# Contracting all 96 staged key rows, with a block of zeros, when the latents are turned token-major

## The chip, the cores and the metric

The kernel runs on one core of one Trainium2 chip. The metric is the device time of one execution in microseconds (us). The kernel before takes 785.53 us, the median of three runs (784.25 to 786.36). Five engines work beside each other: TensorE (PE in the profile; PEld are its weight loads), VectorE (DVE), ScalarE (ACT), GpSimd (POOL) and the queue that issues DMAs (SP). They are tied together by semaphores only.

## The reference

A macaron block on an input of 16 sequences of 512 tokens with 128 features: half a feed-forward layer, attention, half a feed-forward layer, each on a layer norm with a residual. The attention has 16 heads of 64, and keys and values come from one latent of 32 numbers per token:

```python
q_blhd = jnp.einsum('bld,dhk->blhk', x_bld, Wq)
latent_bll = jnp.einsum('bld,dc->blc', x_bld, Wkv_down)
k_blhd = jnp.einsum('blc,chk->blhk', latent_bll, Wk_up)
v_blhd = jnp.einsum('blc,chk->blhk', latent_bll, Wv_up)
attn = jnp.einsum('bqhd,bkhd->bhqk', q_blhd, k_blhd) / jnp.sqrt(HD)      # causal mask, softmax
y_blhd = jnp.einsum('bhqk,bkhd->bqhd', attn, v_blhd)
return jnp.einsum('bqhd,hdo->bqo', y_blhd, Wout)
```

The feed-forward layer is one product with an int4-quantised matrix plus a rank-16 product. The output is 16 x 512 x 128 in float32.

## The kernel before, in words

The products with `Wk_up` and `Wv_up` are folded into the query and output weights at the start, so that scores are taken between folded queries of 32 numbers and the latents themselves, and the probabilities weigh the latents themselves. The matmuls on scores run in float32r, a one-pass form. To keep accuracy, every number is split into a high and a low part. `keys_staged` holds the latents of a sequence feature-major, [96, 512], in three blocks of 32 rows: high, low, high. The queries are stacked in the same way.

The work is a software pipeline over sequences. A round (`one_round`, t = -2 to 16) has 44 steps u, and in one round four sequences are in four stages: sequence t+2 goes through its front (`prep`: norm, feed-forward, keys, queries, latents), sequence t+1 has its row maxima taken (`top`), sequence t its scores, exponentials and weighted sums (`attend`), and sequence t-1 its output product and second feed-forward (`end`). Which piece stands at which step is in tables of numbers (`FRONT_AT`, `MAX_AT`, `TAIL_AT` and so on). Each engine walks through the steps in order, and waits on semaphores.

The names that matter here, with their lines in the kernel before:

- `front_unit` (L993) issues the front on TensorE. Its last unit, `LATENT_UNIT`, is the one touched (L1033 to L1037): four matmuls, one for each 128 tokens, take a 128-token piece of `keys_staged` as weights and the constant `pair_sum` as the moving operand. `pair_sum` is two identity blocks on top of each other, so that high and low are added and the result is the latents token-major, 128 tokens by 32. ACT copies it to `lat_staged` (L798). In the steady rounds this unit stands at step 41 of 44, between the scores of steps 41 (L912) and 42 (L916).
- `score` (L893) takes the scores, in L912 (two matmuls of 256 columns) or L916 (one of up to 512). Before each the engine waits until ACT has taken the exponentials of the score before the last (L748, into `first_probs` or `later_probs`), since the scores have two PSUM banks.
- `max_unit` (L966, the matmuls in L988) and DVE's L1243 find the row maxima of the next sequence.
- `tail_unit` at step 43 (L1095) is the second feed-forward product. DVE closes it in L1331, and only then may `front_unit` of the next round's step 1 (L1018) use the same bank.
- The maxima of the first eight heads go through a DMA on SP (`place_max`, L451, `q_stack<-max_t`) into the query stack. Step 0 of the next round, its first score, waits for its landing (L900). In SP's queue this DMA stands behind the twelve DMAs of `stack_queries(0)` (L419), which wait for the low part of the queries at step 31 (`q_low`, L1350).
- `split_keys` (L1198), on DVE in the opening, makes `pair_sum`.

Of the kernel before, what the change touches and what calls it, by code (L numbers as in the profile page):

```python
# [5 lines left out]
F32 = mybir.dt.float32  # L6
F32R = mybir.dt.float32r
# [4 lines left out]
P = 128  # L12
B, L, D = 16, 512, 128
H, HD, LD = 16, 64, 32
# [7 lines left out]
KS = 3 * LD  # L22
# [84 lines left out]
def wait_batch(eng, sem, t, off, per, k):  # L107

    if t * per + off * per + k > 0:
        eng.wait_ge(sem, t * per + off * per + k)  # L110


def nth(par):

    return DMA // 2, DMA - DMA // 2 * par
# [94 lines left out]
def macaron_block(nc, x, wq, wkv_down, wk_up, wv_up, wout, ffn_w, ffn_bias, ffn_a, ffn_b, out):  # L210
    ctx = ExitStack()
    with ctx:
        def sb(name, shape, dt=F32):
            return ctx.enter_context(nc.sbuf_tensor(name, shape, dt))
# [24 lines left out]
        query_low = sb("query_low", [P, H // 2, 2, LD], F32R)  # L239
        wkv_high = sb("wkv_high", [P, KS], F32R)  # L240
        wkv_low = sb("wkv_low", [P, KS], F32R)
        pair_sum = sb("pair_sum", [2 * LD, LD], F32R)
        w_out = sb("w_out", [P, G, D])
        w_ffn = sb("w_ffn", [P, D])
        absmax = sb("absmax", [P, 4])
# [24 lines left out]
        keys_staged = sb("keys_staged", [KS, L], F32R)  # L270
# [117 lines left out]
        def is_first(t):  # L388

            return t == -2  # L390


        def low_by_pool(t):

            return t == -1

        def front_bank(t, u):
            own = (score0, score1, y_bank, den_bank)
            return own[u - QUERY_UNIT] if is_first(t) and QUERY_UNIT <= u < QUERY_UNIT + G else aux
# [425 lines left out]
        def _(pe):  # L825

            def warm(n):

                for _ in range(n):
                    nc.tensor.matmul(den_bank[:, 0:P], ones[:], ones[:], start=True, stop=True)  # L830
# [12 lines left out]
            def centre_weights():  # L843

                warm(WARM[2])
                pe.wait_ge(w_dve, 3)
                pe.wait_ge(const_made, 6)
                nc.tensor.matmul(score1[:, 0:D], centering[:], quant[:, 1], start=True, stop=True).then_inc(w_pe, 1)
# [40 lines left out]
            def one_round(t, par):  # L889
# [103 lines left out]
                def front_unit(u):  # L993
                    bank = front_bank(t, u)
                    if is_first(t) and u == 1:
                        centre_weights()
                        warm(WARM[3])
                        pe.wait_ge(w_dve, 4)
                    if is_first(t) and u == KEYS_UNIT:
                        pe.wait_ge(w_dve, 5)  # L1000
                    if is_first(t) and QUERY_UNIT <= u < QUERY_UNIT + G:
                        pe.wait_ge(w_dve, 6 + (u - QUERY_UNIT) // 2)
                        pe.wait_ge(f_free, KEYS_UNIT)
                    else:
                        wait_batch(pe, f_free, t, 2, F_UNITS, u)
                    if low_by_pool(t) and KEYS_UNIT <= u <= LATENT_UNIT:
                        pe.wait_ge(low_made, 2 if u == LATENT_UNIT else 1)
                    if end:
                        turns = sum(at <= front_at[u] for at in (PROJECT_AT[-1], *TAIL_AT))
                        wait_batch(pe, t_free, t, -1, T_UNITS, turns)  # L1010
                    if u in (0, 2):
                        if u == 0:
                            wait_batch(pe, x_loaded[par], t, 2, *nth(par))
                        for i in range(TT):
                            if u == 2:
                                wait_batch(pe, f_normed, t, 2, TT, i + 1)
                            of = xn[:, i, :] if u else x_in[:, par, i, :]
                            last = nc.tensor.transpose(bank[:, i * P:(i + 1) * P], of, identity[:])  # L1018
                    elif u == 1:
                        for i in range(TT):  # L1020
                            last = nc.tensor.matmul(bank[:, i * D:(i + 1) * D], x_t[:, i * P:(i + 1) * P], w_ffn[:],  # L1021
                                                    start=True, stop=True)
                    elif u < LATENT_UNIT:
                        if u == KEYS_UNIT:
                            out, high, low = bank[0:KS, :], wkv_high[:], wkv_low[:]
                        else:
                            out, g = bank[:], u - QUERY_UNIT
                            high, low = (w[:, 2 * g:2 * (g + 1)].rearrange("p j e c -> p (j e c)")
                                         for w in (query_high, query_low))
                        nc.tensor.matmul(out, low, x_high[:], start=True, stop=False)  # L1030
                        nc.tensor.matmul(out, high, x_high[:], start=False, stop=False)  # L1031
                        last = nc.tensor.matmul(out, high, x_low[:], start=False, stop=True)  # L1032
                    else:  # L1033
                        for i in range(TT):
                            last = nc.tensor.matmul(bank[:, i * LD:(i + 1) * LD], keys_staged[0:2 * LD, i * P:(i + 1) * P],  # L1035
                                                    pair_sum[:], start=True, stop=True)
                    last.then_inc(f_full, 1)  # L1037

# [60 lines left out]
                for u in range(SCORES):  # L1099
# [22 lines left out]
                    if prep and u in front_at:  # L1122
                        if t == -1 and u == front_at[0]:
                            pe.wait_ge(f_free, LATENT_UNIT)
                            keep_awake(AWAKE)
                        if is_first(t) and u == front_at[LATENT_UNIT]:
                            transpose_values()
                        front_unit(front_at.index(u))
                        if is_first(t) and u == front_at[LATENT_UNIT]:
                            value_products()  # L1130
# [10 lines left out]
        def _(dve):  # L1141
# [5 lines left out]
            def link(ins):  # L1147
                chain[0] += 1
                ins.then_inc(w_chain, 1)
                dve.wait_ge(w_chain, chain[0])  # L1150
# [6 lines left out]
            for i in range(TT):  # L1157
                last = nc.vector.bn_stats(f_stats[:, 0, i, :], x_in[:, 0, i, :])
            last.then_inc(f_dve, 1)
            dve.wait_ge(f_dve, 1)  # L1160
            for i in range(TT):
                last = nc.vector.bn_aggr(f_mv[:, 0, i, :], f_stats[:, 0, i, :])
# [35 lines left out]
            def split_keys():  # L1198

                dve.wait_ge(wkv_loaded, 3 * DMA)  # L1200
                dve.wait_ge(const_made, 5)
                nc.vector.tensor_copy(pair_sum[0:LD], identity[0:LD, 0:LD])
                nc.vector.tensor_copy(pair_sum[LD:2 * LD], identity[LD:2 * LD, LD:2 * LD])
                kv = wkv3[:].rearrange("p r c -> p (r c)")
                link(nc.vector.tensor_copy(wkv_high[:], kv))
                nc.vector.tensor_tensor(wkv_low[:], kv, wkv_high[:].bitcast(F32), ALU.subtract).then_inc(w_dve, 1)

            def one_round(t, par):
# [101 lines left out]
                for u in range(SCORES):  # L1310
# [55 lines left out]
                    if is_first(t) and u == stats_at:  # L1366
                        split_keys()
                        keep_queries(0)
# [43 lines left out]
```

## Time and profile before

| what | value |
|---|---|
| median of three runs | 785.53 us (784.25 to 786.36) |
| profiled execution, span | 781.8 us |
| PE busy | 765.0 us, 98% of the span |
| PEld busy | 590.5 us, 76% |
| DVE busy | 623.4 us, 80% |
| ACT busy | 509.2 us, 65% |
| POOL busy | 650.0 us, 83% |
| granted TensorE clock, mean | 0.989 |

The page gives the profiled execution by its span, from the first to the last instruction; the device time of a run also holds what lies around it, so that the median stands 3.7 us above the span. The busy time of PE is that of matmuls whose ends are modelled, and which overlap each other: 98% busy does not say that the engine never waits. Where it waited is better seen in the starts of the weight loads (PEld), since a load that is held back starts late.

### The profile page before, as it was taken

How to read it: one execution, taken by the hardware profiler on the slowest of the kernel's cores; microseconds unless marked ns; L12 is line 12 of the kernel's file. 1: busy time of each engine (PE TensorE's matmuls, PEld its weight loads, DVE VectorE, ACT ScalarE, POOL GpSimd, SP SyncE). 2: the span in 40 equal slices, each digit the busy share in tenths (PEclk: the TensorE clock that was granted, in tenths of full speed). 3: DMA queues.
4: the chain of work that ended last, by engine and by line, in shares of the span. 5: the costliest groups of instructions: out<-in, count | busy, mean ns of one | idle time of the engine just before them, and what ended most of it. 6: DMA issues, size and time to landing. Idle time of an engine off the chain costs nothing.

```text
span 781.8 us, 20714 instructions
## 1 busy us (share of the span) xinstructions
PE 765.0 (98%) x7632; PEld 590.5 (76%) x7632; DVE 623.4 (80%) x1982; ACT 509.2 (65%) x995; POOL 650.0 (83%) x449
## 2 busy tenths in 40 slices
PE   7899999999999999999999999999999999999997
PEld 6697778787787878778787877778777777867665
DVE  4698888888888788788878879887887889776635
ACT  6367775766676576667767666776766676655670
POOL 5546798898888989898898989889898988888892
PEclk8799999999999999999999999999999999999999
DMA  5746371625537262543726164463616345360101
GB/s 119 174 114 159 70 170 30 158 66 123 131 83 169 45 149 62 134 120 82 171 59 150 47 147 107 93 161 73 137 52 149 96 110 131 79 147 3 30 1 42
DMA packets 81141, 80.99 MB, mean 104 GB/s; under 512 B 16064, under 2 KB 68560, under 8 KB 81040
## 3 DMA queue, kind: packets, MB, share of 16 engines
q1 hardware_dynamic: 80480, 78.47, 43.2%
q10 hardware_dynamic: 560, 1.20, 0.6%
q8 instruction: 61, 1.00, 0.5%
q14 instruction: 40, 0.33, 0.1%
HBM read 9.90 MB, written 8.39 MB: 23 GB/s over the span
## 4 chain that ended last, share of the span: by engine, by line
PE 91%; DVE 3%; ACT 2%; POOL 1%; issue 1%; SPq 1%; DMA 0%; DVEq 0%; POOLq 0%; ACTq 0%
PE bank L952 18%; PE bank L988 17%; PE bank L916 15%; PE bank L912 9%; PE bank L925 8%; PE bank L1079 7%; PE bank L1030 2%; PE bank L1032 2%; PE bank L1031 2%; PE bank L1018 2%; PE bank L1021 2%; PE bank L1095 2%; SPq L419 1%; PE bank L1035 1%; PE bank L1092 1%
## 5 line engine op out<-in xcount | busy, mean ns | idle before, releaser
L1243 DVE TENSOR_REDUCE strip_max<-bank 128x8 f32<-128x512 f32 (+1 forms) x384 | 254.2, 683 | 50.9 <-PE bank L988 50.2
L748 ACT ACTIVATE later_probs<-bank 128x512 f32<-128x512 f32 x384 | 216.2, 601 | 67.5 <-PE bank L916 41.3
L748 ACT ACTIVATE first_probs<-bank 128x384 f32<-128x384 f32 (+1 forms) x320 | 157.5, 513 | 134.9 <-PE bank L916 70.1
L625 POOL TENSOR_TENSOR totals<-totals,later_probs 128x1024 f32<-128x1024 f32 x124 | 227.5, 1834 | 12.5 <-POOL totals L625 0.4
L625 POOL TENSOR_TENSOR totals<-first_probs,later_probs 128x1536 f32<-128x1536 f32 x62 | 215.6, 3478 | 26.0 <-ACT later_probs L748 26.0
L988 PE MATMUL bank<-keys,q_stack 118*128 118x512 f32 (+7 forms) x1024 | 215.1, 303 | 1.5 <-DMA q_stack<-q_high 0.7
L916 PE MATMUL bank<-q_stack,keys 119*128 119x384 f32 (+1 forms) x448 | 185.3, 422 | 2.4 <-ACT later_probs L748 1.3
L988 PEld LDWEIGHTS bank<-keys,q_stack 118*128 118x128 f32 x1024 | 177.0, 191 | 12.5 <-DVE maxima L1243 1.1
L1243 DVE TENSOR_REDUCE maxima<-bank 128x1 f32<-128x512 f32 (+1 forms) x192 | 128.2, 681 | 2.2 <-PE bank L988 2.0
L916 PEld LDWEIGHTS bank<-q_stack,keys 119*128 119x128 f32 x448 | 82.7, 188 | 45.3 <-ACT first_probs L748 16.2
L912 PE MATMUL bank<-q_stack,keys 119*128 119x256 f32 x512 | 114.0, 304 | 0.6 <-DMA q_stack<-max_t 0.4
L912 PEld LDWEIGHTS bank<-q_stack,keys 119*128 119x128 f32 x512 | 82.4, 189 | 30.7 <-ACT later_probs L748 17.2
L952 PE MATMUL bank<-later_probs,lat 128*32 128x384 f32 (+2 forms) x1536 | 99.8, 383 | 0.0
L632 POOL TENSOR_TENSOR y_norm<-y_sb,y_norm 128x512 f32<-128x512 f32 x60 | 76.6, 1288 | 15.5 <-DVE y_norm L1278 15.5
L952 PEld LDWEIGHTS bank<-later_probs,lat 128*32 128x32 f32 x1536 | 43.1, 109 | 53.5 <-issue 35.0
L1079 PE MATMUL bank<-w_out,y_norm 128*128 128x128 f32 x512 | 69.1, 278 | 1.3 <-POOL y_norm L614 1.3
L1079 PEld LDWEIGHTS bank<-w_out,y_norm 128*128 128x128 f32 x512 | 63.1, 191 | 5.7 <-issue 3.8
L952 PE MATMUL bank<-first_probs,lat 128*32 128x512 f32 x512 | 66.7, 592 | 0.3 <-ACT y_sb L754 0.2
L1278 DVE STREAM_SHUFFLE y_norm<-den_inv 128x128 f32<-128x128 f32 x240 | 54.2, 308 | 0.5
L925 PE MATMUL bank<-totals,row_ones 128*32 128x128 f32 x1512 | 50.2, 273 | 0.0
L754 ACT ACTIVATE y_sb<-bank 128x512 f32<-128x512 f32 x64 | 38.4, 601 | 16.9 <-PE bank L952 16.9
L1350 DVE TENSOR_TENSOR q_low<-bank,q_high 128x512 fp32r<-128x512 f32 x60 | 41.0, 684 | 9.5 <-ACT q_high L782 9.5
(156 smaller groups left out, 911.4 us busy)
## 6 DMA issues: line engine op xcount, KB each, us to landing
q_stack<-q_high SPq DMA_DIRECT2D x252, 128.0 KB, 2.4
q_stack<-q_low SPq DMA_DIRECT2D x128, 128.0 KB, 2.4
x_in<-in_L_attn_x_bld_dram SPq DMA_DIRECT2D x16, 256.0 KB, 3.2
out_dram<-x SPq DMA_DIRECT2D x16, 256.0 KB, 3.3
x_back<-out_dram SPq DMA_DIRECT2D x16, 256.0 KB, 2.9
out_dram<-x2b SPq DMA_DIRECT2D x15, 256.0 KB, 2.3
keys<-keys_staged SPq DMA_DIRECT2D x16, 192.0 KB, 2.9
keys<-keys_staged SPq DMA_DIRECT2D x32, 96.0 KB, 2.8
```

The source lines that it names most:

```text
L625: nc.gpsimd.tensor_tensor(total, first_probs[g % 2][:, :, P:] if j == 1 else total, probs_of(g, j)[:], ALU.add).then_inc(added, 1)
L632: nc.gpsimd.tensor_tensor(y_norm[:, g, :], y_sb[:, g, :], y_norm[:, g, :], ALU.mult).then_inc(y_normed, 1)
L748: nc.scalar.activation(out, score_bank(t, u)[:, 0:heads * cols].rearrange("p (e q) -> p e q", e=heads), ACT.Exp).then_inc(exp_done, 1)
L912: last = nc.tensor.matmul(out, strips(par, KM, OWN[w]), q_stack[par][:, pair:pair + HG, w, of, :], start=True, stop=True)
L916: last = nc.tensor.matmul(bank[:, 0:heads * (n - P)], strips(par, KM, LATER[j]), q_stack[par][:, pair + e:pair + e + heads, 2 * (j + 1):SU ...
L925: last = nc.tensor.matmul(den_bank[e * LD:(e + 1) * LD, 0:P], row_ones[:, row:row + LD], of[:, e, :], start=start, stop=stop)
L952: last = nc.tensor.matmul(y_bank[e * LD:(e + 1) * LD, j * P:L], lat[(par + off) % 2][:, j, :], probs_of(g, j)[:, e, 0:L - P * j], start=(j ...
L988: last = nc.tensor.matmul(bank[:, col:col + n], queries, strips((par + off) % 2, KC, SEEN[w]), start=True, stop=True)
L1079: last = nc.tensor.matmul(out_tile(t, i), y_norm[:, g, i * P:(i + 1) * P], w_out[:, g, :], start=(g == 0), stop=(g == G - 1))
L1243: nc.vector.tensor_reduce(out, bank[:].rearrange("q (b k) -> q b k", k=strip), AX.X, ALU.max).then_inc(a_free, 1)
L1278: last = nc.vector.stream_shuffle(y_norm[:, g, i * P:(i + 1) * P], den_inv[:], [g * TT + i] * LD)
L1350: nc.vector.tensor_tensor(q_low[:, g // 2, :, g % 2, :], front_bank(t, QUERY_UNIT + g)[:].rearrange("p (w q) -> p w q", q=HALF_TILE), q_hi ...
```

## The change

The four matmuls of `LATENT_UNIT` contract all 96 rows of `keys_staged` and not the first 64. `pair_sum` grows to 96 rows, and its third block is zeros, so that the second copy of the high part adds nothing. One memset in `split_keys` writes the zeros, between the two copies that are there.

```diff
-        pair_sum = sb("pair_sum", [2 * LD, LD], F32R)
+        pair_sum = sb("pair_sum", [KS, LD], F32R)
...
                         for i in range(TT):
-                            last = nc.tensor.matmul(bank[:, i * LD:(i + 1) * LD], keys_staged[0:2 * LD, i * P:(i + 1) * P],
+                            last = nc.tensor.matmul(bank[:, i * LD:(i + 1) * LD], keys_staged[:, i * P:(i + 1) * P],
                                                     pair_sum[:], start=True, stop=True)
                     last.then_inc(f_full, 1)
...
                 nc.vector.tensor_copy(pair_sum[0:LD], identity[0:LD, 0:LD])
+                nc.vector.memset(pair_sum[2 * LD:KS].bitcast(F32), 0.0)
                 nc.vector.tensor_copy(pair_sum[LD:2 * LD], identity[LD:2 * LD, LD:2 * LD])
```

`LD` is 32 and `KS` 96. On PE, ACT and SP the instructions stand in the same order as before, row for row. This is PE around the unit at the end of a steady round, before and after alike (the shapes are those of the output):

```order
L916 MATMUL bank<-q_stack,keys 128x512
L988 MATMUL bank<-keys,q_stack 128x512
L912 MATMUL bank<-q_stack,keys 128x4x64 x2
L1035 MATMUL bank<-pair_sum,keys_staged 128x32 x4
L916 MATMUL bank<-q_stack,keys 128x512
L988 MATMUL bank<-keys,q_stack 128x448
L988 MATMUL bank<-keys,q_stack 128x64
L912 MATMUL bank<-q_stack,keys 128x4x64 x2
L1095 MATMUL bank<-w_ffn,x_t 128x128 x4
```

Nothing moved there; the four matmuls only have more rows. On DVE one row is added in the opening. Before:

```order
L1223 BN_AGGR f_mv<-f_stats 128x2 x4
L1202 CAST pair_sum<-identity 32x32
L1203 CAST pair_sum<-identity 32x32
L1205 CAST wkv_high<-wkv 128x96
L1206 TENSOR_TENSOR wkv_low<-wkv,wkv_high 128x96
L1180 TENSOR_SCALAR query_high<-bank 128x4x32 x2
```

and after, on the same engine at the same place:

```order
L1224 BN_AGGR f_mv<-f_stats 128x2 x4
L1202 CAST pair_sum<-identity 32x32
L1203 MEMSET pair_sum 32x32
L1204 CAST pair_sum<-identity 32x32
L1206 CAST wkv_high<-wkv 128x96
L1207 TENSOR_TENSOR wkv_low<-wkv,wkv_high 128x96
L1180 TENSOR_SCALAR query_high<-bank 128x4x32 x2
```

The memset stands ahead of the second copy, and all that follows on DVE is one place later and one line further down.

## Rows read from the trace of the kernel before

**Rows 1.** The page's chain that ended last, share of the span by engine.

```profile
PE 91%; DVE 3%; ACT 2%; POOL 1%; issue 1%; SPq 1%; DMA 0%; DVEq 0%; POOLq 0%; ACTq 0%
```

**Rows 2.** Groups by line and shape: count | busy us, mean ns | idle before.

```profile
L1035 PEld LDWEIGHTS bank<-pair_sum,keys_staged 64*128 64x128 f32 x64 | 8.3, 186 | 2.9 <-DVE q_low L1350 0.9
...
L1031 PEld LDWEIGHTS bank<-x_high,wkv_high 128*96 128x96 f32 x16 | 2.7, 171 | 0.0
```

**Rows 3.** Timeline of PE, single matmuls: start us, length us, engine, line.

```profile
231.28 0.28 PE L912 MATMUL bank<-q_stack,keys 119*128 119x256 f32 x1
...
231.85 0.26 PE L1035 MATMUL bank<-pair_sum,keys_staged 64*128 64x32 f32 x1
...
232.80 0.28 PE L912 MATMUL bank<-q_stack,keys 119*128 119x256 f32 x1
```

**Rows 4.** Timeline of PEld in the same stretch.

```profile
231.49 0.52 PEld L1035 LDWEIGHTS bank<-pair_sum,keys_staged 64*128 64x128 f32 x4
232.03 0.19 PEld L916 LDWEIGHTS bank<-q_stack,keys 119*128 119x128 f32 x1
...
232.81 0.98 PEld L1095 LDWEIGHTS bank<-w_ffn,x_t 128*128 128x128 f32 x8
```

**Rows 5.** Timelines of ACT and DVE in the same stretch.

```profile
231.10 0.60 ACT L748 ACTIVATE later_probs<-bank 128x512 f32<-128x512 f32 x1
...
230.52 0.68 DVE L1350 TENSOR_TENSOR q_low<-bank,q_high 128x512 fp32r<-128x512 f32 x1
```

**Rows 6.** Timeline of PEld, the round's end that follows.

```profile
234.35 0.30 PEld L912 LDWEIGHTS bank<-q_stack,keys 119*128 119x128 f32 x2 [0.56 <-DMA q_stack<-max_t]
...
235.55 0.47 PEld L1018 LDWEIGHTS bank<-identity,x_in 128*128 128x128 f32 x4
```

**Rows 7.** Timeline of PEld, the end of the next round.

```profile
278.66 0.64 PEld L1095 LDWEIGHTS bank<-w_ffn,x_t 128*128 128x128 f32 x5
279.22 0.30 PEld L912 LDWEIGHTS bank<-q_stack,keys 119*128 119x128 f32 x2
...
280.73 0.20 PEld L1018 LDWEIGHTS bank<-identity,x_in 128*128 128x128 f32 x2 [0.25 <-issue]
```

**Rows 8.** Timeline of PEld, first and last of eight round ends.

```profile
188.38 0.30 PEld L1095 LDWEIGHTS bank<-w_ffn,x_t 128*128 128x128 f32 x2
188.84 0.19 PEld L912 LDWEIGHTS bank<-q_stack,keys 119*128 119x128 f32 x1 [0.16 <-DMA q_stack<-max_t]
...
684.77 0.75 PEld L1095 LDWEIGHTS bank<-w_ffn,x_t 128*128 128x128 f32 x6
685.65 0.30 PEld L912 LDWEIGHTS bank<-q_stack,keys 119*128 119x128 f32 x2
```

**Rows 9.** Timeline of SP, its DMA issues in two rounds.

```profile
222.97 1.15 SPq L419 DMA_DIRECT2D q_stack<-q_high  x2
...
226.06 2.05 SPq L419 DMA_DIRECT2D q_stack<-q_low  x1
...
232.06 0.53 SPq L451 DMA_DIRECT2D q_stack<-max_t  x1
...
268.48 1.15 SPq L419 DMA_DIRECT2D q_stack<-q_high  x2
...
276.08 0.53 SPq L451 DMA_DIRECT2D q_stack<-max_t  x1
```

**Rows 10.** The tile max_t: its DMAs from issue to landing.

```profile
DMA to landing us min/median/max: 2.2/2.3/3.6
```

**Rows 11.** Timeline of DVE behind the round end of rows 7, and in the opening.

```profile
279.53 1.13 DVE L1331 SCALAR_TENSOR_TENSOR x2b<-bank,t_rstd,x2b 128x128 f32<-128x128 f32 x4 [0.42 <-PE bank L1095]
...
14.37 0.29 DVE L1180 TENSOR_SCALAR query_high<-bank 128x128 fp32r<-128x128 f32 x1 [1.07 <-PE bank L866]
```

**Rows 12.** Timelines of PE and PEld in the first rounds.

```profile
26.70 0.50 PE L1035 MATMUL bank<-pair_sum,keys_staged 64*128 64x32 f32 x3 [0.80 <-DVE q_low L1350]
...
98.55 0.30 PEld L912 LDWEIGHTS bank<-q_stack,keys 119*128 119x128 f32 x2 [0.40 <-issue]
```

## The prediction

> **What bounds the kernel now.** I read the chain of work that ended last first: PE holds 91% of it and no other engine more than 3% [rows 1]. So time has to be found on PE or in what PE waits for. Next I read the groups by line with the shapes kept apart: the touched unit is 64 matmuls, four in each of 16 rounds, and their 64-row weight loads take 186 ns each [rows 2]. Then I went through the timelines of PE and its weight loads around one unit. The reader should see when a load starts. Usually it starts as soon as the matmul ahead of it does, and runs beside it: the second L912 matmul starts at 232.80 and the L1095 load behind it at 232.81, 0.01 us later [rows 3, 4]. At the touched unit it does not. The second L912 matmul starts at 231.28 and the first L1035 load only at 231.49, 0.21 later; the last L1035 matmul starts at 231.85 and the L916 load only at 232.03, 0.18 later [rows 3, 4]. The operands of the loads were there: the low part that L1035 waits for ended at 231.20, and the exponential that L916 waits for at 231.70 [rows 5]. What differs is the number of rows in use: 118 to 128 around it, 64 in it. The array is drained when that changes, at both ends of the unit.
>
> The Trainium skill states this, "TensorEngine Tiling (Array Packing)", Key Properties: changing the tiling mode, not just the tile, drains the TensorE. It gives no price; the two delays above are this trace's.
>
> Last I read what ends the rounds. Step 0 of a round waits for the landing of the maxima. I went through the 14 round ends behind the steady units (t = 0 to 13). In eight the L912 load of step 0 starts late because of that landing. The last L1095 load of the round starts 0.19 before its group's end, the pace of loads is 0.11, and what is beyond is held time: 188.84 - 188.49 - 0.11 = 0.24 in the first of the eight and 685.65 - 685.33 - 0.11 = 0.21 in the last [rows 8]. All eight, in order: 0.24, 0.64, 0.13, 0.31, 0.07, 0.17, 0.27, 0.21. Five ends are free: in rows 7 the load comes 0.11 behind the one ahead. One, at 98.55, is late by 0.40 [rows 12]; the row says only issue, and I put it down to ACT's exponential of step 42, which step 0 also needs.
>
> **What the change costs and gives, one unit.** With 96 rows the unit should run in the same full-array form as its neighbours, which have 118 to 128. From the second L912 matmul (231.28) to the L916 load (232.03) it takes 0.75 now [rows 3, 4]. Without the drains: the first load at once, the next behind the L912 matmul's 256 columns at 0.12 (232.80 to the first L1095 matmul is that long), three more steps at the pace of L1095's loads, (0.98 - 0.19) / 7 = 0.11 [rows 4]. That is 0.45, at 231.73. The exponential ends at 231.70 and a semaphore takes some time, so I put the load at 231.75. Gain: 232.03 - 231.75 = 0.28 us a unit. If only the way in is freed it is 0.11; the lower bound is 0, the upper 0.30.
>
> No 96-row load stands in the trace. A 64-row load takes 186 ns and one of 128 rows and 96 columns 171 ns [rows 2]. That bounds a 96-row load of 128 columns to about 0.17 to 0.20 us, beside a matmul; four loads a unit cannot lose more than 0.02 each even if nothing covers them, and I take 0.
>
> The memset of 32 x 32 is between nothing and 0.3 us (the larger L1180 instruction takes 0.29). DVE idles 1.07 us before L1180, waiting for PE's L866 [rows 11], so it costs nothing. Were that cover gone, it would be 0.3 once.
>
> **What of it reaches the end.** The gain falls at step 41, and three steps later PE stands at step 0's wait.
>
> - Held ends (eight). The landing is fixed by SP: the twelve query DMAs start at 222.97, at a point of the round before step 41, the maxima's DMA is issued at 232.06 [rows 9], and 2.3 us later [rows 10], at 234.36, it has landed; L912 starts at 234.35 [rows 6]. PE coming 0.28 earlier only waits 0.28 longer. One thing comes back: behind a free end PE loses 0.25 at L1018 [rows 7], since DVE's L1331 closes the bank only at 280.66 [rows 11]; behind the 0.64 wait there is no such idle [rows 6]. So a held time under 0.25, when it grows by 0.28, saves the rest of 0.25 in the round that follows: 0.01 + 0.12 + 0.18 + 0.08 + 0.04 for 0.24, 0.13, 0.07, 0.17 and 0.21. Sum 0.43.
> - Free ends (five). In rows 9 the other round issued its DMA 7.6 us, not 9.1, after its first query DMA, at 276.08: landed at 278.4, 0.84 before L912 at 279.22. Worked out in the same way, the five margins lie between 0.5 and 0.9, so 0.28 fits. L1331 waits for L1095, with 0.42 of DVE idle before it [rows 11], so it comes earlier too. 5 x 0.28 = 1.40.
> - The end at 98.55: ACT, which has its own queue of exponentials, comes forward less than PE; I estimate 0.20 of the 0.28.
> - The first two rounds: at 26.70 the unit waits 0.80 for DVE and is followed by 64-row work [rows 12], so 0; the second group has keep-awake matmuls around it and a busy DVE, between 0 and 0.28; I take 0.15.
>
> Sum: 0.43 + 1.40 + 0.20 + 0.15 = 2.18 us. The profiled span of 781.8 becomes 779.6. The median stands 3.7 above the span, and I take that as unchanged: 785.5 - 2.2 = 783.3 us.
>
> **Rivals.**
>
> 1. *The whole gain passes.* If the landing moves with PE, or the held ends are held by something that the drains feed, all 13 later units give 0.28, and with 0.20 and 0.15: 13 x 0.28 + 0.35 = 4.0, so 781.5. For it: the held times are short, 0.07 to 0.64. Against it: the landing at 234.36 and the start at 234.35 agree, and the DMA's place in SP's queue is set before step 41.
> 2. *Nothing changes.* 96 rows may count as another form than 118, so that the drains stay; 785.5. For it: no 96-row operand is in the trace. Against it: 118 and 119 rows already run with 128 without delay, so the form is not the exact row count.
> 3. *Slower.* The 96-row loads may not run beside the matmul ahead of them. All four matmuls use the same rows, and each load would wait as the L1035 and L916 loads do now: about 0.21 a step instead of 0.11. Five steps are 1.05 instead of 0.75, 0.30 more a unit. Free ends: 5 x 0.30 = 1.5. Held ends: 8 x 0.30 less what the holds absorb (each at most 0.30, 1.7 in all), 0.7, and what these waits gave back before, min(0.25, held) for the ones that vanish, 1.3. With 0.5 for the first rounds: 4.0, so 789.5. It decides from the point where a load's delay exceeds the 0.11 pace. Against it: the 128-row L1095 load starts 0.01 after a matmul on 119 rows [rows 3, 4].
>
> The Trainium skill speaks for rival 3, "TensorE: Matmul & The Clock Gate", Part 3, The mechanism: loads overlap with matmuls in flight only when they use another row group. By that rule full-array loads would never run ahead, and the kernel would lose. The trace disagrees by the 0.01 us just named, so I give the rule little.
>
> **How the numbers follow.** What a measurement of this kernel can tell from no change is about 0.3%, 2.4 us, or 783.2. Chances: the forecast 0.61 (its own range 782.4 to 784.3, from 0.17 to 0.30 a unit and the spread of the runs), rival 1 0.13, rival 2 0.18, rival 3 0.08. The forecast of 783.3 lies on the bound itself, so it is split: 0.28 faster, 0.33 same. Faster: 0.28 + 0.12 from rival 1 + 0.01 from rival 2 = 0.41. Slower: 0.07 from rival 3 + 0.01 from rival 2 = 0.08. Same: 0.51. The range for 8 in 10 runs from 781.3 (half of rival 1) to 785.8 (most of rival 2), and leaves rival 3 out.
>
> **What would show it.** In the profile after, the L1035 loads have 96 rows and 186 to 191 ns. The first starts within 0.02 of the second L912 matmul, not 0.21; the L916 load comes about 0.11, not 0.18, behind the last L1035 matmul, or right behind ACT's exponential. The held times at the eight ends grow by 0.28, and the five free ends come 0.28 earlier each. I am wrong if the 0.21 stays (rival 2), if loads inside the unit spread beyond 0.11 (rival 3), or if the held times do not grow while rounds get shorter (rival 1).

## The result, and the profile after

The changed kernel takes 782.27 us (median of 20 runs, 779.29 to 787.16) against 786.48 for the kernel before (20 runs, 781.05 to 788.78): a ratio of 0.9958, 95% interval 0.9943 to 0.9973, or 3.3 us less (2.1 to 4.5). The ratio on record is not that of the two medians, which lie 4.2 us apart; all differences below go by such ratios to the kernel before, unless medians are named. The forecast was 2.2 us less. A second set on another occasion, further down, gave 0.9974 (0.9954 to 0.9993), 2.0 us less.

The profiled execution after has a span of 783.2 us, longer than the 781.8 before. That is the opening (the rounds up to t = 0), not the change. Views of the first 50 us, before and after (length, busy time of the engines, granted clock of TensorE, DMA share, GB/s):

```profile
0.00:50.00 50.00, 42.63 (x259) 34.44 (x259) 32.05 (x101) 26.58 (x36) 25.93 (x51) 0.83 0.58 133
```

```profile
0.00:50.00 50.00, 42.72 (x239) 34.80 (x240) 29.31 (x91) 24.50 (x33) 24.67 (x50) 0.76 0.57 133
```

The granted clock is a mean over stretches at 2.4 and at 1.2 GHz: 0.83 before, 0.76 after. In the same 50 us PE got through 259 matmuls before and 239 after. The end at 98.55 [rows 12] is at 101.10 after:

```profile
101.10 0.30 PEld L912 LDWEIGHTS bank<-q_stack,keys 119*128 119x128 f32 x2 [0.39 <-issue]
```

That is 2.55 us later, in one execution. In the other traces of kernels with the change this load stands between 98.00 and 102.72, so the change does not fix it. From that end to the last instruction it is 781.8 - 98.55 = 683.3 before and 783.2 - 101.10 = 682.1 after, 1.2 less.

Now the touched unit. The groups by line after, which answer to [rows 2]:

```profile
L1035 PEld LDWEIGHTS bank<-pair_sum,keys_staged 96*128 96x128 f32 x64 | 8.5, 191 | 0.9 <-DVE q_low L1351 0.9
L1035 PE MATMUL bank<-pair_sum,keys_staged 96*128 96x32 f32 x64 | 8.4, 245 | 0.8 <-DVE q_low L1351 0.8
```

A load takes 191 ns where 64 rows took 186. The timeline of one unit, single matmuls of PE first and then the weight loads, answers to [rows 3, 4]:

```profile
234.59 0.28 PE L912 MATMUL bank<-q_stack,keys 119*128 119x256 f32 x1
...
234.96 0.26 PE L1035 MATMUL bank<-pair_sum,keys_staged 96*128 96x32 f32 x1
...
234.59 0.53 PEld L1035 LDWEIGHTS bank<-pair_sum,keys_staged 96*128 96x128 f32 x4
235.06 0.19 PEld L916 LDWEIGHTS bank<-q_stack,keys 119*128 119x128 f32 x1
```

The first L1035 load starts with the second L912 matmul, at 234.59. Before it came 0.21 later. The L916 load follows at 235.06, 0.47 after that matmul, where it took 0.75. In all 13 units from t = 1 on, this distance is 0.47 to 0.48, against 0.75 before.

What ends the rounds, answering to [rows 6 to 8]. A held end, and a free one, in the timeline of PEld after:

```profile
325.62 0.86 PEld L1095 LDWEIGHTS bank<-w_ffn,x_t 128*128 128x128 f32 x7
326.94 0.19 PEld L912 LDWEIGHTS bank<-q_stack,keys 119*128 119x128 f32 x1 [0.46 <-DMA q_stack<-max_t]
...
281.12 0.53 PEld L1095 LDWEIGHTS bank<-w_ffn,x_t 128*128 128x128 f32 x4
281.57 0.30 PEld L912 LDWEIGHTS bank<-q_stack,keys 119*128 119x128 f32 x2
...
283.08 0.31 PEld L1018 LDWEIGHTS bank<-identity,x_in 128*128 128x128 f32 x3 [0.25 <-issue]
```

At 326.94 the load is 0.54 late beyond the pace of 0.11. At 281.57 it is on time, and the idle of 0.25 at L1018 is there as before. Counted over the 13 ends behind t = 1 to 13, nine are held, for 4.8 us together; before it was eight, for 2.0. So part of what the units gave went into waiting for the landing. How large a part can't be read from one execution each: another trace with 64 rows, further down, has 3.5 us of held time. The chain that ended last points the same way; compare [rows 1]:

```profile
PE 79%; SPq 7%; DVE 6%; DMA 2%; ACT 2%; issue 2%; POOL 1%; DVEq 0%; POOLq 0%; ACTq 0%
```

SP's queue and the DMA had 1% between them before and now have 9%. This too varies between executions: 5% in the other trace with 64 rows, 6% in the second one of the changed kernel.

### The profile page after: what moved, and what is told of

Same layout as the page of the kernel before. It is cut to its first block, busy times and chain, and to the rows that moved or that the text cites. A ratio compares the mean times of both kernels' runs of the same rounds, so it can differ in the third digit from the quotient of the medians.

```text
span 783.2 us, 20715 instructions
## 1 busy us (share of the span) xinstructions
PE 764.2 (98%) x7632; PEld 591.6 (76%) x7632; DVE 623.7 (80%) x1983; ACT 507.5 (65%) x995; POOL 650.0 (83%) x449
## 4 chain that ended last, share of the span: by engine, by line
PE 79%; SPq 7%; DVE 6%; DMA 2%; ACT 2%; issue 2%; POOL 1%; DVEq 0%; POOLq 0%; ACTq 0%
PE bank L952 16%; PE bank L988 14%; PE bank L916 12%; PE bank L925 7%; PE bank L912 7%; PE bank L1079 7%; SPq L419 7%; DMA q_stack<-max_t 2%; PE bank L1021 2%; PE bank L1018 2%; PE bank L1030 2%; PE bank L1032 2%; PE bank L1031 2%; PE bank L1095 1%; PE bank L1042 1%
## 5 line engine op out<-in xcount | busy, mean ns | idle before, releaser
L916 PE MATMUL bank<-q_stack,keys 119*128 119x384 f32 (+1 forms) x448 | 185.2, 422 | 2.4 <-ACT later_probs L748 1.3
L912 PE MATMUL bank<-q_stack,keys 119*128 119x256 f32 x512 | 114.0, 304 | 2.8 <-DMA q_stack<-max_t 2.6
L916 PEld LDWEIGHTS bank<-q_stack,keys 119*128 119x128 f32 x448 | 82.7, 188 | 44.9 <-ACT first_probs L748 16.2
L912 PEld LDWEIGHTS bank<-q_stack,keys 119*128 119x128 f32 x512 | 82.4, 189 | 33.3 <-ACT later_probs L748 17.2
```

The source lines that it names most:

```text
L912: last = nc.tensor.matmul(out, strips(par, KM, OWN[w]), q_stack[par][:, pair:pair + HG, w, of, :], start=True, stop=True)
L916: last = nc.tensor.matmul(bank[:, 0:heads * (n - P)], strips(par, KM, LATER[j]), q_stack[par][:, pair + e:pair + e + heads, 2 * (j + 1):SU ...
```

## The experiments

Theory 1 is that of the prediction: each unit loses two drains, 0.28 us, and at a held end the gain only lengthens the wait for the maxima. Theory 2: the landing does not limit, and the whole gain passes. Theory 3: the drains are not the cause at all.

**The changed kernel again.** No edit. What was expected:

> The changed kernel once more, beside the others. Theory 1 (each unit gives 0.28 us by losing two drains, but at a round end where PE waits for the landing of the maxima the gain only lengthens that wait): 2.2 to 3.5 us under the kernel before, the held time at the held ends grown by 0.28, and which ends are held differing from the earlier trace by where SP's long DMA issues fall. Theory 2 (the landing does not limit, all 13 later units pass on their 0.28): 4.0 us under. Theory 3 (the drains are not the cause, the time comes from the changed opening): no drain-sized step at L1035 in the trace, or a step there with no change of the rounds' lengths.

Measured: 0.9974 (0.9954 to 0.9993), 2.0 us under the 785.77 of before, a little less than the 2.2 to 3.5 expected. The trace has the unit at 0.47 to 0.48 again, and nine held ends for 4.8 us. 4.0 us (theory 2) is outside this interval of 0.5 to 3.6, though inside the first one. Theory 3 is better judged by the next run.

**The constant and its memset alone.** The matmuls contract 64 rows:

```diff
-                            last = nc.tensor.matmul(bank[:, i * LD:(i + 1) * LD], keys_staged[:, i * P:(i + 1) * P],
-                                                    pair_sum[:], start=True, stop=True)
+                            last = nc.tensor.matmul(bank[:, i * LD:(i + 1) * LD], keys_staged[0:2 * LD, i * P:(i + 1) * P],
+                                                    pair_sum[0:2 * LD], start=True, stop=True)
```

> The changed kernel with the constant of 96 rows and its memset, but the matmuls contract 64 rows as before: the memset alone. Theories 1 and 2: the same as the kernel before within 0.1%, with the 0.21 and 0.18 us around L1035 as before. Theory 3: 3 us under the kernel before, as the changed one.

Measured: 0.9995 (0.9977 to 1.0012), with the unit at 0.75 again in all 13 rounds. So theory 3 falls: the changed opening alone gives nothing that can be seen. The memset is one instruction of 0.09 us on DVE:

```profile
13.71 0.09 DVE L1203 MEMSET pair_sum<- 32x32 f32 x1
```

This trace serves as a second look at the rounds of before, and there six ends are held and seven free, not eight and five. The six are held for 0.98, 0.42, 0.45, 1.01, 0.42 and 0.26: 3.5 us, where the first trace had 2.0.

**The landing out of the way.** The maxima's DMA goes behind the first three of SP's twelve query DMAs:

```diff
                         stack_head(sp, par, half, e, range(2, 3) if early else range(3))
+                        if e == 0 and between:
+                            between()
...
-                    stack_queries(0)
-                if attend and top and t > 0:
-                    place_max(0)
+                    stack_queries(0, (lambda: place_max(0)) if ahead else None)
+                if ahead and not prep:
+                    place_max(0)
```

With the change:

> The changed kernel, with the DMA of the first maxima issued in SP's queue behind the first three of the twelve query DMAs instead of behind all twelve, so that it lands about 6 us earlier. Theory 1: no round end is held for the landing; the rounds last 44.84 us (45.12 less 0.28) and the time is about 4 us under the kernel of before with the same move, and 1.5 to 3 us under the changed kernel. Theory 2: the same as the changed kernel within 0.5 us, since the landing did not limit. Theory 3: nothing is said about the landing; the same as the changed kernel.

and on the kernel before:

> The kernel before (64 rows) with the same move of the maxima's DMA. Theory 1: held ends vanish, rounds last 45.12; only the held time that was not given back goes, 0.5 to 2 us under the kernel before, and the 0.21 and 0.18 us in front of and behind L1035 stay. Theory 2: the same as the kernel before within 0.5 us. The distance between this kernel and the changed one with the move is the clean worth of the change: theory 1 and 2 say 4.0 us (13 x 0.28 + 0.35), theory 3 says it is what it was without the move.

SP's timeline of the first shows the new place. It answers to [rows 9], where this DMA was issued at 232.06, 9.1 us behind the first query DMA; here it is 1.9:

```profile
222.72 1.15 SPq L419 DMA_DIRECT2D q_stack<-q_high  x2
223.91 0.59 SPq L419 DMA_DIRECT2D q_stack<-q_low  x1
224.62 0.53 SPq L451 DMA_DIRECT2D q_stack<-max_t  x1
```

No end is held for the landing in either kernel. So a round can be read off directly, from the first score load of one round to the next (lines are moved by three; L915 is L912). Timeline of PEld, with the change:

```profile
278.04 0.30 PEld L915 LDWEIGHTS bank<-q_stack,keys 119*128 119x128 f32 x2
...
322.89 0.19 PEld L915 LDWEIGHTS bank<-q_stack,keys 119*128 119x128 f32 x1
```

and without it, with the idle behind the round's start:

```profile
279.76 0.30 PEld L915 LDWEIGHTS bank<-q_stack,keys 119*128 119x128 f32 x2
...
281.27 0.31 PEld L1021 LDWEIGHTS bank<-identity,x_in 128*128 128x128 f32 x3 [0.24 <-issue]
...
324.89 0.19 PEld L915 LDWEIGHTS bank<-q_stack,keys 119*128 119x128 f32 x1
```

44.85 us with the change and 45.13 without: 0.28 a round. The times: 0.9930 (0.9904 to 0.9956) with the change and 0.9982 (0.9963 to 1.0001) without it, medians 780.28 and 784.26 us, 4.0 apart. That is the 4.0 which the whole gain should be. Beside the kernels without the move (2.0 in the same set, 3.3 in the first) it suggests that the landing kept back a part, but the intervals are too wide to show it by the times alone. Against the changed kernel without the move the gain is 3.5 us (0.9930 against 0.9974), more than the 1.5 to 3 expected; the interval of the kernel with 64 rows and the move reaches no change. Theory 2 falls on the rounds themselves: held ends are there without the move and gone with it.

**65 rows.**

```diff
-... keys_staged[:, i * P:(i + 1) * P],
-                                                    pair_sum[:], start=True, stop=True)
+... keys_staged[0:2 * LD + 1, i * P:(i + 1) * P],
+                                                    pair_sum[0:2 * LD + 1], start=True, stop=True)
```

> The changed kernel, but the four matmuls contract 65 rows: one row more than before, the last times zero. Theory 1 (the array's form changes between 64 and more rows, and that costs a drain at both ends): as with 96 rows, the first L1035 load within 0.01 us of the second L912 matmul and the L916 load at 0.45 to 0.48 behind it (before: 0.21 and 0.75), time 2 to 3.5 us under the kernel before. Rival (what counts is how full the array is, or that all rows of keys_staged are read): a delay between the two, nearer to 0.21 and 0.75, and the time of the kernel before.

The timelines of PE (one matmul) and PEld:

```profile
231.26 0.29 PE L912 MATMUL bank<-q_stack,keys 119*128 119x256 f32 x1
...
231.26 0.54 PEld L1035 LDWEIGHTS bank<-pair_sum,keys_staged 65*128 65x128 f32 x4
231.73 0.19 PEld L916 LDWEIGHTS bank<-q_stack,keys 119*128 119x128 f32 x1
```

Measured: 0.9957 (0.9939 to 0.9975), 3.4 us under the kernel before. One row more than 64 does what 96 do: no delay at the first load, 0.47 to L916, in all 13 rounds. So what counts lies between 64 and 65 rows (the form of the array, in the prediction's words), and not how many rows are used.

**Alternating 96 and 64 rows.**

```diff
-... keys_staged[:, i * P:(i + 1) * P],
-                                                    pair_sum[:], start=True, stop=True)
+... keys_staged[0:(KS, 2 * LD)[i % 2], i * P:(i + 1) * P],
+                                                    pair_sum[0:(KS, 2 * LD)[i % 2]], start=True, stop=True)
```

> The changed kernel, with the four matmuls of a unit contracting 96, 64, 96, 64 rows: four changes of form where before had two. Theory 1 (each change costs about 0.1 us): the first load at once, each later load about 0.19 behind the matmul ahead of it, the L916 load 0.87 to 0.95 behind the second L912 matmul (before 0.75, changed 0.47); the time 1 to 2.5 us over the kernel before. Rival (a unit pays once, or by rows): between 0.47 and 0.75, and a time between the two kernels.

```profile
371.01 0.84 PEld L1035 LDWEIGHTS bank<-pair_sum,keys_staged 96*128 96x128 f32 x4
371.88 0.19 PEld L916 LDWEIGHTS bank<-q_stack,keys 119*128 119x128 f32 x1
```

Measured: 1.0020 (1.0004 to 1.0036), 1.6 us over the kernel before. The first load comes at once, and the four loads take 0.84 where they took 0.53 after; the L916 load follows 0.87 behind the first load. Four changes of form cost 0.87 - 0.47 = 0.40, 0.10 each. The two changes of before cost 0.28, and not evenly: the second L1035 load stood at 0.21 + 0.11 = 0.32 behind the L912 matmul and now stands at 0.12, so that 0.20 was lost on the way in, behind a matmul of 256 columns, and 0.08 on the way out. The rival, one price for a unit, would have stayed under 0.75.

**The earlier DMA once more, and one step further.** The changed kernel with the earlier DMA was run again as a base:

> The changed kernel with the earlier DMA of the maxima once more, as the base for the next one: 5 to 6 us under the kernel before, rounds of 44.85 us, no held end.

Measured: 0.9912 (0.9891 to 0.9932), median 779.63 us. That is 6.9 us under the kernel before, more than the 5 to 6 expected; the rounds last 44.83 to 44.87 us but for one of 45.03, and no end is held. On top of it the transposes of the new input go one step later:

```diff
-FRONT_AT = [1, 4, 12, 16, 19, 30, 33, 37, 41]
+FRONT_AT = [2, 4, 12, 16, 19, 30, 33, 37, 41]
```

> The same with the transposes of the new input (L1018) one step later, at step 2 and not 1, so that DVE's L1331 has closed their bank when PE comes to them. If the 0.25 us that PE idles at L1018 behind every free end is the next bound, rounds last about 44.6 and the time is 2.5 to 3.5 us under the kernel with the earlier DMA. If ACT's exponentials are right behind, the scores of steps 2 and 3 wait for them instead and the time is the same; if the later transposes hold up the first feed-forward product at step 4 (L1021, through ACT's copy), PE idles there, and it is up to 5 us slower.

Measured: 0.9940 (0.9923 to 0.9958), median 782.52 us, 2.9 us above the base's: all five runs lie above all five of the base, where a gain of 2.5 to 3.5 had been the first of the three cases. The waits of PEld show why the rounds hardly changed. With the base:

```profile
PEld bank L1021 <- issue: 5.3, 14, 1.2
```

and with the later transposes:

```profile
PEld bank L928 <- ACT first_probs L751: 2.4, 13, 0.2
...
PEld bank L1021 <- issue: 1.6, 2, 1.1
```

The idle at L1021 (L1018 in the kernel before) falls by 3.7 us, but a wait for ACT's exponentials of 2.4 us appears, 0.19 in each of 13 rounds. Most rounds last 44.73, not 44.85: 0.12 less, not 0.25. In the profiled one the opening was slow: the first score load of the round behind 98.55 stood at 102.72, against 98.00 in the base. Of these 4.7 us 4.4 were there at the unit of t = -1 already (its first L1038 load, L1035 before, at 62.03 against 57.59), and the edit does not touch those rounds: their places come from another table, `OPENING_FRONT_AT`. Why all five runs are longer is not settled.

## Why the prediction was right

- *The drains.* Right, and to the hundredth: 0.28 a unit (0.75 to 0.47). ACT's exponential sets the last 0.02, as forecast: the L916 load starts 0.05 behind the exponential's end in every one of these units, and the unit of t = -1, with no score behind it, went from 0.75 to 0.45. 65 rows and the alternation show that it is the change of form; the rounds without held ends show 45.13 to 44.85. One side term was wrong: with only the way in freed the gain was put at 0.11, and the rows give the 0.20 worked out above.
- *The cost of more rows.* Right: 191 and not 186 ns, hidden beside the matmuls. The memset of 0.09 us is not seen in the time.
- *What reaches the end.* The mechanism was right: at held ends the gain became held time, and with the landing moved away it came back. It shows best in the thirteen rounds from the end at 98.55 (t = 0) [rows 12] to the end at 685.65 (t = 13) [rows 8], which leave the opening out. The changed kernel ends them at 687.03, from 101.10 on:

```profile
687.03 0.30 PEld L912 LDWEIGHTS bank<-q_stack,keys 119*128 119x128 f32 x2 [0.44 <-DMA q_stack<-max_t]
```

With the earlier DMA they run from the first to the second of these loads, with the change and then without it:

```profile
98.70 0.30 PEld L915 LDWEIGHTS bank<-q_stack,keys 119*128 119x128 f32 x2 [0.39 <-issue]
...
681.99 0.30 PEld L915 LDWEIGHTS bank<-q_stack,keys 119*128 119x128 f32 x2
```

```profile
99.49 0.30 PEld L915 LDWEIGHTS bank<-q_stack,keys 119*128 119x128 f32 x2 [0.40 <-issue]
...
686.38 0.30 PEld L915 LDWEIGHTS bank<-q_stack,keys 119*128 119x128 f32 x2
```

| one trace of each | thirteen rounds, us | held in them, us |
|---|---|---|
| before | 587.10 | 2.0 |
| 64 rows, with the constant and its memset | 588.69 | 3.5 |
| changed | 585.93 | 4.8 |
| changed, again | 586.33 | 4.8 |
| 65 rows | 587.11 | 5.7 |
| before, earlier DMA | 586.89 | 0 |
| changed, earlier DMA | 583.29 | 0 |
| changed, earlier DMA, again | 583.22 | 0 |

Without held ends the change is worth 3.6 to 3.7 us in these rounds, which is 13 x 0.28. With them it is less: the terms of the forecast for these rounds, 0.43 + 1.40, say 1.8, and the two traces with 64 rows lie 0.8 to 2.8 above the two of the changed kernel. In the trace with 65 rows the held time took it all: about 3.6 us more of it than before, and rounds of the same length.
- *The size, 2.2 us.* It lies inside both intervals (2.1 to 4.5 and 0.5 to 3.6), and below the 3.3 of the first. The step that was less firm than put is the count of eight held and five free ends. It was read from one execution and taken as fixed. In the other trace with 64 rows it was six and seven. The same sum then gives 7 x 0.28 = 1.96 for the free ends and nothing back at the held ones, which are all over 0.25: 2.3 with the two last terms. That the sum hardly moves is in part luck. And the ends that are held moved: after, the end at 146.94 is held for 1.05 us. Its DMA was issued in time, as SP's timeline shows, but needed 3.6 us to land, not the usual 2.3. The longest landing in [rows 10], before, was 3.6 as well:

```profile
143.30 0.53 SPq L451 DMA_DIRECT2D q_stack<-max_t  x1
...
146.94 0.30 PEld L912 LDWEIGHTS bank<-q_stack,keys 119*128 119x128 f32 x2 [0.97 <-DMA q_stack<-max_t]
```

So the forecast that the same eight ends would be held 0.28 longer each was wrong end by end, and about right in sum. The distance between 2.2 and 3.3 is within the interval; what makes it, if it is more than noise, stays open.
- *The small terms.* The end at 98.55 was to give 0.20 of the 0.28. It gave 0.29: from the second L912 matmul ahead of the unit to that load it took 2.01 in the three traces with 64 rows and 1.71 to 1.72 in the six with 65 or 96. The 0.15 for the first two rounds can't be told from the spread of the opening; the unit of t = -1 itself became 0.30 shorter.
- *The rivals.* The whole gain passing needed the landing moved. Nothing changing is refuted by the 0.00 between the L912 matmul and the L1035 load; loads that no longer run ahead are refuted by that and by the pace of 0.11 inside the unit, which is as before.

## What to carry to other kernels

In a stream of matmuls look at where the weight load starts against the matmul ahead of it: a load that comes 0.1 to 0.2 us late with its operands there may stand at a change of the array's form, as here between 64 and more rows, and rows of zeros that keep the form cost nothing that these traces show. Before counting such a gain, follow it to the next wait that PE shares with another queue, and see whether that wait has slack; here a DMA at the end of SP's queue kept a part, and moving that DMA gave 3.5 us with the change (0.9930 against 0.9974), and 1.4 us without it, which can't be told from nothing. Read such slack from more than one execution.

## What the runs showed that was not expected

- A like delay stands elsewhere in the kernel, where the number of weight columns changes. One of these places, in the trace of before, with the last matmul on 32 columns and the load of 128 behind it:

```profile
271.80 0.27 PE L925 MATMUL bank<-totals,row_ones 128*32 128x128 f32 x1
...
272.00 0.19 PEld L916 LDWEIGHTS bank<-q_stack,keys 119*128 119x128 f32 x1 [0.20 <-issue]
```

In the trace of before 114 loads for the scores follow a matmul on 32 weight columns, and none starts less than 0.20 us behind it: with one exception they start 0.20 behind a matmul that streams 128 columns, 0.31 behind one of 256 and 0.52 behind one of 512. Between 96 and 128 weight columns there is no such delay (0.00 in all 14 places from L1032 to L916). It looks like the same drain, but no run tried to remove it; what it costs the rounds is open.
- The DMA of the maxima landed after 2.1 to 3.8 us in traces of kernels that differ little, and single issues of the query DMAs on SP took up to 2.05 us before [rows 9] and up to 2.4 us in the other traces, where most take 0.6. Which issues were long changed from one execution to the next.
- The opening differs by some microseconds between executions: the load at 98.55 before stands between 98.00 and 102.72 in the ten traces, and the granted clock of the first 50 us lies between 0.73 and 0.90. The clock changed several times there between its two levels, 1.2 and 2.4 GHz, while PE worked and waited by turns, and stayed at 2.4 GHz from 41 to 47 us on until the last microseconds. In these traces that spread of 4.7 us is larger than that of the thirteen rounds, in which traces of like kernels differ by 0.1 to 1.6 us.
